# A transformer block on one core: three projection operations put on ScalarE with x loaded a block ahead, and attention with packed inverses, other shares of the powers and earlier loads of queries

**Profile.** How to read it: one execution, slowest core, us unless ns; L and a number is a source line. 1 busy time by engine, 2 the same in 40 slices (tenths; PEclk the granted TensorE clock), 3 DMA queues, 4 the chain that set the end, 5 groups by cost and what they waited for, 6 DMA issues and landing times. The chain is left out here.

```text
span 3110.2 us, 63349 instructions
## 1 busy us (share of the span) xinstructions
PE 2889.9 (93%) x25008; PEld 1333.6 (43%) x25008; DVE 2280.3 (73%) x2397; ACT 1693.4 (54%) x2096; POOL 318.1 (10%) x207
## 2 busy tenths in 40 slices
PE   6898859999999998999999997789999999999997
PEld 4777743333333333333333333334444444444443
DVE  4999978888898888888798886675555454645553
ACT  2434338888788887888788884442222222222221
POOL 2676740000000000000000000000000000000000
PEclk8999979999999999999999998899999999999999
DMA  4233342211121112220122101211010101101000
GB/s 151 84 90 91 90 116 63 65 32 29 44 72 39 29 29 63 56 59 6 46 63 70 32 19 45 97 66 41 1 41 1 41 4 38 42 1 41 1 14 14
DMA packets 161842, 149.72 MB, mean 48 GB/s; under 512 B 79648, under 2 KB 128800, under 8 KB 161568
## 3 DMA queue, kind: packets, MB, share of 16 engines
q1 hardware_dynamic: 152288, 112.27, 12.9%
q0 software_dynamic: 9280, 33.56, 3.1%
HBM read 103.84 MB, written 41.94 MB: 47 GB/s over the span
## 5 line engine op out<-in xcount | busy, mean ns | idle before, releaser
L777 ACT ACTIVATE squares<-pair_ps 128x1024 f32<-128x1024 f32 (+3 forms) x1152 | 1064.5, 962 | 235.1 <-PE pair_ps L714 211.6
L870 DVE TENSOR_TENSOR powers<-squares 128x2048 f32<-128x2048 f32 (+3 forms) x416 | 836.9, 2035 | 189.5 <-ACT squares L777 187.8
L732 PE MATMUL pair_ps<-powers,v_grp 128*32 128x512 f32 (+3 forms) x4608 | 561.0, 561 | 26.9 <-ACT squares L777 21.3
L742 PE MATMUL pair_ps<-powers,ones 128*32 128x512 f32 (+3 forms) x4608 | 558.1, 558 | 0.0
L1108 PE MATMUL ring<-hT_mid,w_gate 128*128 128x512 f16 x1536 | 359.0, 384 | 22.1 <-DVE hid L1320 12.6
L1211 ACT ACTIVATE silu<-ring,unscale 128x512 f32<-128x512 f32 x128 | 87.8, 686 | 535.7 <-PE ring L1108 535.7
L1108 PE MATMUL ring<-hT_mid,w_up 128*128 128x512 f16 x1536 | 352.6, 379 | 0.0
L1122 PE MATMUL y_ps<-w_down,kept 128*128 128x512 f16 x1536 | 340.4, 382 | 10.6 <-DVE kept L1360 10.6
L1320 DVE SCALAR_TENSOR_TENSOR hid<-ring,unscale,silu 128x512 f32<-128x512 f32 x128 | 95.8, 748 | 298.3 <-ACT silu L1211 298.3
L714 PE MATMUL pair_ps<-q_stack,k_stack 128*32 128x512 f16 (+3 forms) x4096 | 292.8, 359 | 6.2 <-ACT totals L769 5.1
L714 PEld LDWEIGHTS pair_ps<-q_stack,k_stack 128*32 128x32 f16 x4096 | 114.0, 97 | 318.6 <-issue 260.8
(11 more groups left out here) (146 smaller groups left out, 3160.7 us busy)
## 6 DMA issues: line engine op xcount, KB each, us to landing
k_stack<-qk_scr SPq DMA_DIRECT2D x112, 128.0 KB, 4.2
x_in<-in_x SPq DMA_DIRECT2D x32, 256.0 KB, 3.0
v_scr<-v_out SPq DMA_DIRECT2D x32, 256.0 KB, 2.0
qk_scr<-qk_round SPq DMA_DIRECT2D x32, 256.0 KB, 2.6
qk_scr<-qk_rest SPq DMA_DIRECT2D x32, 256.0 KB, 2.8
first_q<-qk_scr SPq DMA_DIRECT2D x64, 128.0 KB, 3.4
v_grp<-v_scr SPq DMA_DIRECT2D x32, 256.0 KB, 4.4
q_stack<-qk_scr SPq DMA_DIRECT2D x64, 128.0 KB, 3.1
```

What stands on the lines that cost most here:

```text
L732: mm = pe.matmul(sums_ps(j)[hh * D:(hh + 1) * D, 0, n0:], v_grp[:, i, hh * D:(hh + 1) * D], both(powers, st, POWBUF)[:, hh, n0:], start=(i ...
L742: mm = pe.matmul(sums_ps(j)[hh * D:(hh + 1) * D, 1, n0:], ones[:, :], both(powers, st, POWBUF)[:, hh, n0:], start=(i == 0), stop=(st == ch ...
L777: act.activation(half(squares, u, SQBUF)[:, :, n0:], score_ps(u)[:, :, n0:], ACT.Square).then_inc(squares_ready, 1)
L870: op = dve.tensor_tensor(pw[:, :, n0:], sq[:, :, n0:], sq[:, :, n0:], ALU.mult)
```

**Timings so far.**

| what | value |
|---|---|
| time, median of 3 runs | 3113.61 us (3112.78 to 3114.58) |
| profiled execution: time, span | 3111.77 us, 3110.2 us |
| busy share of the span: PE, DVE, ACT, POOL | 93%, 73%, 54%, 10% |
| 200 to 300 us (projection): busy PE, DVE, ACT, POOL; granted clock | 89.90, 94.11, 40.05, 71.38 us; 0.92 |
| 420 to 460 us (end of projection, start of attention): PE busy | 10.71 us of 40 |
| 500 to 700 us (attention): busy PE, DVE, ACT; granted clock | 195.30, 179.67, 173.46 us; 1.00 |
| 1100 to 1300 us (attention, across an end of a group): PE busy | 184.76 us of 200 |
| 1900 to 3110 us (end of attention, feed-forward): PE busy | 1141.90 us |
| projection step, from one csq on ACT (249.04) to the next (261.13) | 12.09 us |

**Reference program.**

```python
mod = (_silu(c) @ wmod).reshape(c.shape[0], 6, 1, -1)
sa, ca, ga, sb, cb, gb = (mod[:, i] for i in range(6))      # ga, gb: kept away from 0
h = _layernorm(x) * (1 + ca) + sa
q, k, v = jnp.split(h @ w_qkv, 3, axis=-1)                  # each to 16 heads of 32
q, k = apply_rope(q, cos, sin), apply_rope(k, cos, sin)
q = layernorm(q, ln_scale, ln_bias)                         # over the 32 of a head
k = layernorm(k, ln_scale, ln_bias)
a = jnp.tril(jnp.einsum('bhnd,bhmd->bhnm', q, k) ** 4)
out = jnp.einsum('bhnm,bhmd->bhnd', a / a.sum(-1, keepdims=True), v)
x = x + ga * (merge_heads(out) @ w_out)
h = _layernorm(x) * (1 + cb) + sb
x = x + gb * ffn_2to4(h, w_gate, w_up, w_down)
```

**Modification.** In the projection, the cast of hT, the cast of qkT to f16 and the normalising of x leave VectorE. ScalarE now does them: the cast of hT is a Copy, the f16 part is formed from PSUM by the same Identity with scale and bias that forms qkT, and x is normalised as x * rstd + shift, where VectorE computes the small shift. The orders of the lists are changed, x is loaded three blocks ahead instead of two, and two more steps at each end are written out.

In the attention, the denominators of a chunk (one row for each head) are packed by DMA to 128 partitions x 16 elements, inverted there, written to DRAM and broadcast back. Queries are declared free by a later score matmul instead of by the numerators, and queries are loaded first, v second and keys third. Of the 40 steps of a group whose powers VectorE and ScalarE halved, 11 remain halved. On the diagonal the corner of the squares is masked first and then squared by ScalarE, and VectorE raises only the columns to its right. Totals are taken earlier in ScalarE's list, and the two score halves come together where a bank of PSUM is swapped.

```diff
 # projection, SyncE
-                if live(s + 2):
-                    t = s + 2
-                    wait(sp, xn_ready, t - 1)
-                    sp.dma_start(x_in[par][:, :], x_v[t]).then_inc(x_loaded[par], 16)
+                for t in ((0, 1) if isinstance(s, int) and s == FIRST else (s + 3,)):
+                    if live(t):
+                        dst = t % 2 if isinstance(s, int) else 1 - par
+                        wait(sp, xn_ready, t - 1)
+                        sp.dma_start(x_in[dst][:, :], x_v[t]).then_inc(x_loaded[dst], 16)
 # projection, TensorE, before the transposes of qkn
                     wait(pe, qkT_ready, t)
+                    wait(pe, round_ready, t)
 # projection, VectorE
-                    dve.tensor_copy(hT_parts[odd][0][:, :, :], hT[:, :, :]).then_inc(hT_rounded, 1)
...
-                    dve.tensor_copy(qk_round[odd][:, :, :].rearrange("p c n -> p (c n)"), qkT[:, :]).then_inc(round_ready, 1)
...
-                    dve.tensor_scalar(xn[par][:, :], x_in[par][:, :], x_mv[:, 0:1], x_rstd[:, :],
-                                      ALU.subtract, ALU.mult).then_inc(xn_ready, 1)
...
+                    dve.tensor_scalar(x_shift[:, :], x_mv[:, 0:1], x_rstd[:, :], -1.0, ALU.mult, ALU.mult).then_inc(xshift_done, 1)
 # projection, ScalarE
+                    act.activation(hT_parts[odd][0][:, :, :], hT[:, :, :], ACT.Copy).then_inc(hT_rounded, 1)
...
+                    act.activation(qk_round[odd][:, :, :].rearrange("p c n -> p (c n)"), qkT_ps[:, :], ACT.Identity,
+                                   bias=keep["qk_bias"][:, :], scale=keep["qk_scale"][:, :]).then_inc(round_ready, 1)
...
+                    wait(act, xshift_done, t + 1)
+                    wait(act, xT_ready, t - 1)
+                    act.activation(xn[par][:, :], x_in[par][:, :], ACT.Identity, bias=x_shift[:, :],
+                                   scale=x_rstd[:, :]).then_inc(xn_ready, 1)
 # attention, shares of the powers and places in VectorE's list
-        by_act = [st for st in range(S) if st not in diagonals and steps[st][1] % 3 == 0]
+        by_act = [st for st in range(S) if st not in diagonals and steps[st][0] >= 3 and steps[st][1] % 8 == 4]
+        on_act = sorted(by_act + diagonals)
-        NORMAL_AT = [chunk_end[j] + WEIGH_LAG + 2 for j in range(NCH)]
+        PACKED_AT = [chunk_end[j] + WEIGH_LAG + 3 for j in range(NCH)]
+        NORMAL_AT = [chunk_end[j] + WEIGH_LAG + 7 for j in range(NCH)]
 # attention, TensorE: scores, numerators, order of a step
+                        if part == 0 and h == 0 and r == 0 and (st - 1 in chunk_end or st == 0 and not is_first(g)):
+                            mm.then_inc(q_free, 1)
...
-                    if hh == 0 and st in chunk_end:
-                        mm.then_inc(q_free, 1)
...
+                    late = any((s - at) % S == 0 and (swap - 2 * at) % SCOREBUF == 2 for at, swap in
+                               ((chunk_end[j] + WEIGH_LAG + 1, swap_after(j)) for j in range(NCH)))
                     scores(g, HALVES * s)
+                    if late:
+                        scores(g, HALVES * s + 1)
                     if begun:
                         numerators(of, turn - WEIGH_LAG)
-                    scores(g, HALVES * s + 1)
+                    if not late:
+                        scores(g, HALVES * s + 1)
 # attention, ScalarE
+            def corner(g, st):
...
+                act.activation(both(powers, st, POWBUF)[:, :, n0:n0 + P], both(squares, st, SQBUF)[:, :, n0:n0 + P],
+                               ACT.Square).then_inc(act_powers, 1)
...
+                    totals_here(g, u)
                     act.wait_ge(scores_ready, g * U + (u + 1))
...
+                    if u % HALVES == 1 and st - 1 in diagonals:
+                        corner(g, st - 1)
 # attention, GpSimd's queue
+            def pack(g, j):
+                par = j % 2
+                pool.wait_ge(totals_taken, g * NCH + (j + 1))
+                pool.sem_inc(dma_open, 1)
+                for h in range(HPG):
+                    pool.dma_start(den_packed[par][h * D:(h + 1) * D, :],
+                                   totals[par][h * D:h * D + 1, 1, :].rearrange("o (a b) -> o a b", b=PACK)).then_inc(packed[par], 16)
+
+            def spread(g, j):
+                par = j % 2
+                pool.wait_ge(inverse_ready, g * NCH + (j + 1))
...
+                pool.dma_start(inv_scr[par].rearrange("h (a b) -> (h a) b", b=PACK), inv_packed[par][:, :]).then_inc(inverse_stored[par], 16)
+                pool.wait_ge(inverse_stored[par], (g * (NCH // 2) + (j // 2 + 1)) * 16)
...
+                    pool.dma_start(inv_den[par][h * D:(h + 1) * D, :],
+                                   inv_scr[par, h:h + 1, :].broadcast_to([D, CHUNK])).then_inc(inverse_loaded[par], 16)
 # attention, VectorE
-                dve.reciprocal(inv_den[:, part], totals[j % 2][:, 1, part]).then_inc(inverse_ready, 1)
...
+            def invert(g, j):
+
+                dve.wait_ge(packed[j % 2], (g * (NCH // 2) + (j // 2 + 1)) * (16 * HPG))
+                dve.reciprocal(inv_packed[j % 2][:, :], den_packed[j % 2][:, :]).then_inc(inverse_ready, 1)
+
+            def normalise(g, j):
+
+                dve.wait_ge(inverse_loaded[j % 2], (g * (NCH // 2) + (j // 2 + 1)) * (16 * HPG))
...
-                op = dve.tensor_tensor(pw[:, :, n0:], sq[:, :, n0:], sq[:, :, n0:], ALU.mult)
...
+                op = dve.tensor_tensor(corner, corner, triangle[:, :].unsqueeze(1).broadcast_to([P, HPG, P]), ALU.mult)
...
+                dve.tensor_tensor(pw[:, :, n0 + P:], sq[:, :, n0 + P:], sq[:, :, n0 + P:], ALU.mult).then_inc(dve_powers, 1)
```

More of the change, by code:

```diff
@@ L229, in projection_phase @@
         xrstd_done = sem("xrstd_done")
+        xshift_done = sem("xshift_done")
         xn_ready = sem("xn_ready")
@@ L275, in steps @@
                 step(s, s % 2)
-            with eng.Fori(0, (NB - 2 - PEELED) // 2) as i:
+            with eng.Fori(0, (TAIL - PEELED) // 2) as i:
                 for b in range(2):
                     step(i * 2 + (PEELED + b), b)
-            for s in range(NB - 2, LAST + 1):
+            for s in range(TAIL, LAST + 1):
                 step(s, s % 2)
@@ L386, in step @@
                                       table[:, 1:2, HALF:D].broadcast_to([P, QKH, HALF]), ALU.mult).then_inc(parts_ready, 1)
[L387 to L390, removed]
-                    dve.tensor_copy(hT_parts[odd][0][:, :, :], hT[:, :, :]).then_inc(hT_rounded, 1)
+                if live(s + 2):
+                    t = s + 2
+                    wait(dve, x_loaded[par], dmas(t, par) + 16)
+                    wait(dve, xrstd_done, t)
+                    dve.bn_stats(x_stats[:, :], x_in[par][:, :]).then_inc(xstat_done, 1)
                 if live(s - 2):
@@ L414, in step @@
                     dve.reciprocal(hrstd[:, :], hstd[:, :]).then_inc(hrstd_ready, 1)
+                if live(s - 1):
+                    t = s - 1
+                    wait(dve, hsum_done, t + 1)
+                    wait(dve, cent_ready, t)
+                    dve.tensor_scalar(hmean[:, :], hsum[:, :], 1.0 / D, None, ALU.mult).then_inc(hmean_ready, 1)
                 if live(s + 2):
@@ L444, in step @@
                 odd = 1 - par
+                if live(s - 1):
+                    t = s - 1
+                    wait(act, v_summed, t + 1)
+                    wait(act, v_stored[odd], dmas(t, odd))
+                    act.activation(v_out[odd][:, :], v_ps[:, :], ACT.Copy).then_inc(v_ready, 1)
                 if live(s + 1):
@@ L458, in step @@
                     act.activation(csq[:, :, :], cent[par][:, :, :], ACT.Square).then_inc(csq_ready, 1)
+                if live(s + 1):
+                    t = s + 1
+                    wait(act, hT_ready, t + 1)
+                    wait(act, v_summed, t - 1)
+                    act.activation(hT_parts[odd][0][:, :, :], hT[:, :, :], ACT.Copy).then_inc(hT_rounded, 1)
                 if live(s - 3):
@@ L512, in step, with attention_phase @@
                                        hmean[:, :].unsqueeze(2).broadcast_to([P, QKH, D]), ALU.subtract).then_inc(cent_ready, 1)
+                if live(s - 3):
+                    t = s - 3
+                    wait(pool, round_ready, t + 1)
+                    wait(pool, qkT_ready, t + 1)
+                    wait(pool, rest_stored[odd], dmas(t, odd))
+                    pool.tensor_tensor(qk_rest[odd][:, :, :].rearrange("p c n -> p (c n)"), qkT[:, :],
+                                       qk_round[odd][:, :, :].rearrange("p c n -> p (c n)"),
+                                       ALU.subtract).then_inc(rest_ready, 1)
             steps(pool, step)
-def attention_phase(nc, keep, first_k, first_q, ins, qk_scr, v_scr, att_scr):
+def attention_phase(nc, keep, first_k, first_q, ins, qk_scr, v_scr, att_scr, inv_scr):
     with ExitStack() as ctx:
@@ L542, in attention_phase @@
         ones = sb("ones", [P, D])
-        inv_den = sb("inv_den", [P, CHUNK])
```

(102 more changed lines are left out.)

63 lines of the change are left out of this document (24 added, 39 removed).

**Forecast.** VectorE was taken to bound the projection, with TensorE next, and TensorE the attention. Savings of 46 us in projection steps, 3 us at the drain and 30 us in the attention sum to 79 us, giving 3035 us, range 2980 to 3085.

**Outcome.** The edit saved 3.5% of the run time.

The changed kernel takes 3005.01 us (median of 4 runs, 3000.15 to 3008.13) against 3113.56 us before: a ratio of 0.965 with a 95% interval of 0.9633 to 0.9667, 108.5 us less.

| stage, from the starts of its first matmuls | before, us | after, us | difference |
|---|---|---|---|
| setup, to the first transpose of x | 46.5 | 44.8 | -1.7 |
| projection, to the first score matmul | 406.3 | 342.6 | -63.7 |
| attention, to the start of the last denominators | 1454.3 | 1404.2 | -50.1 |
| from there to the first matmul of the feed-forward part | 17.4 | 22.0 | +4.6 |
| the rest | 1185.7 | 1184.7 | -1.0 |

The account below looks back on a forecast made before the run.

Parts of the forecast that it names:

- 46 us in the projection's steps: Projection: 1.5 us saved in each of some 31 steps, 46 us in all.
- 3 where its pipeline drains: End of the projection: about 3 us saved where the pipeline drains.
- 30 in the attention: Attention: 30 us of TensorE's 64 us idle time won by earlier query loads, earlier totals and a relieved VectorE.
- the right bound and the right successor: Projection: VectorE bounds the step before, busy 94 of 100 us; TensorE becomes the bound after the change.
- The step after the change was taken at 10.5 us: Projection: TensorE's 8.3 us of matmuls plus 2.0 us between blocks make 10.3 us; with short waits, 10.5 us.
- 2.0 us between two blocks of TensorE's matmuls: Projection: from a block's last matmul to the next block's first lie 2.0 us, mostly transposes.
- 0.2 us of short waits around VectorE: Projection: short waits around VectorE raise the expected step from 10.3 to 10.5 us.
- The step at the start: Projection: the step before the change was taken as 12.09 us.
- some 3 us: Projection: f16 cast, normalising of x and cast of hT leave VectorE, some 3 us a step, so it needs about 9.2 us.
- most of the 20 us: Attention: earlier loads of queries should take most of the 20 us TensorE idles before scores that wait for queries.
- VectorE's own gain is otherwise off the path: Attention: TensorE is the bound, so VectorE's relief, 113 us of reciprocals gone, counts only through part of TensorE's idle time.
- The forecast's way to a slower kernel: Attention: VectorE stands for packed denominators or inverses, ScalarE's corners come late; 112 us, about 3180 us; slower 0.07.

**Why the forecast was right, and which of its terms were mis-sized.**

The forecast was 3035 us, 79 us below the kernel before, from 46 us in the projection's steps, 3 where its pipeline drains and 30 in the attention. Measured were 3005.0 us, 108.5 us less: inside the forecast's range (2980 to 3085), with both large terms too small.

**The main cause: VectorE no longer sets the projection's step.** The projection fell from 406.3 to 342.6 us, 63.7 of the 111.9 us between the two traces. With only the orders of the engines' lists put back and the three operations (the cast of hT, the f16 cast of qkT, the normalising of x) left on ScalarE, the kernel took 3005.1 us and the projection 341.2 us: moving the three operations is enough, and the new orders add nothing to it. With the three back on VectorE and the new orders kept it took 3029.8 us, the projection 368.9 us. So the forecast named the right bound and the right successor, TensorE. x was loaded three blocks ahead in both of these runs, and that part was not run by itself; but VectorE stood 0.0 us for the load of x in the kernel before, so the load was not what set its step.

**The step after the change was taken at 10.5 us; it is 9.7 us** (the f16 casts on ScalarE start at 199.17 and 208.88). Two terms were too large. The forecast read 2.0 us between two blocks of TensorE's matmuls as mostly transposes. In the changed kernel the last matmul of a block starts at 203.54, the first of the next at 205.01; take off the 0.23 us that any matmul takes, and 1.24 us are transposes. In the kernel before the transposes of the gap that was read took no longer (257.82 to 259.10, 1.28 us, at a granted clock of 1.00); the other 0.75 us there were a wait for x. At every second block that wait was longer, and a lower clock followed it: a granted clock of 0.63 over 4 us after a stop of 1.94 us, and eight transposes in 1.91 us instead of 1.04. A gap read in a stage that waits holds the wait, and at a worse place the half-speed restart too, not only the work. And 0.2 us of short waits around VectorE were added, which never came: TensorE is busy 100 us of 100.

The step at the start was taken too long as well. 12.09 us is the longer of two steps that alternate (12.09 and 11.88 us between the starts of csq at 249.04, 261.13 and 273.01), and from the first transpose to that of the last block the mean step was 11.46 us. It fell to 9.53 us (355.4 and 295.3 us over 31), 60 us in all. From a mean step of 11.46 us the forecast's 10.5 would have given 30 us, not 46; that 46 came as near to 60 as it did is in part luck. The drain behind fell from 50.9 to 47.3 us, 3.6 us, as forecast.

**VectorE's busy time was not all its own.** The forecast took off "some 3 us" a step by the mean times of the three operations and left VectorE a need of 9.2 us (12.09 less their 3.09 is 9.0); measured were 7.1 us, 73.42 us of 100 in a step of 9.71. Part of its old busy time was standing. In the kernel before, the timeline of the two engines reads (start us, us):

```profile
253.99 2.15 POOL L503 TENSOR_TENSOR qk_rest<-qkT,qk_round 128x1024 f16<-128x1024 f32 x1 [0.71 <-DVE qk_round L406]
...
254.36 2.86 DVE L423 TENSOR_TENSOR qkn<-cent,hrstd 128x1024 f32<-128x1024 f32 x1
```

GpSimd's subtraction ends at 256.14, and VectorE's product, 1.23 us when alone, ends 1.08 us later. In the changed kernel it is the other way round, the one that starts second is the one that waits:

```profile
200.03 1.22 DVE L427 TENSOR_TENSOR qkn<-cent,hrstd 128x1024 f32<-128x1024 f32 x1
200.11 2.93 POOL L514 TENSOR_TENSOR cent<-rot,hmean 128x1024 f32<-128x1024 f32 x1 [0.93 <-DVE hmean L418]
```

The centring takes 1.92 us when alone. The Trainium skill, "SBUF — State Buffer", section Terms, says that VectorE and GpSimd arbitrate for one pair of ports, held for a whole instruction while the loser blocks; the trace agrees, 2.86 us instead of 1.23 for the loser. So of VectorE's 11.4 busy us in a step of 12.1, 1.1 us of qkn (2330 ns on average against 1225) were such standing. The f16 cast took 1.41 us on average then and 0.68 when it was on VectorE in the new order; normalising x took 1.35 us on average, and 0.53 when GpSimd was idle. By these comparisons some 2.6 us of the 11.4 were standing. That fits what the new order won with the operations still on VectorE: 37 us, a step of 10.4 us. But a collision was left there: normalising x now met the centring in every step.

```profile
204.98 2.70 POOL L510 TENSOR_TENSOR cent<-rot,hmean 128x1024 f32<-128x1024 f32 x1 [1.19 <-DVE hmean L427]
205.82 2.14 DVE L442 TENSOR_SCALAR xn<-x_in,x_mv,x_rstd 128x512 f32<-128x512 f32 x1
```

That timeline is of the run with the three operations back. It took 2.14 us where 0.53 us were seen in the kernel before (at 257.15, when GpSimd was idle). In the next step of the kernel before it had met the rest of qkT:

```profile
266.25 3.10 POOL L503 TENSOR_TENSOR qk_rest<-qkT,qk_round 128x1024 f16<-128x1024 f32 x1
...
267.29 2.35 DVE L429 TENSOR_SCALAR xn<-x_in,x_mv,x_rstd 128x512 f32<-128x512 f32 x1
```

Two remedies, then, for one shortage: shorter collisions give part of the time, and with the operations gone the collisions no longer set the step (the centring still takes 2.80 us on average instead of 1.92, and TensorE stays busy).

**The attention was taken at 30 us; it gave 50.1 us, and 4.6 us were lost at its end.** One half was named: with queries freed late and loaded behind the keys the kernel took 3029.7 us and the attention 24.3 us more, 20.1 us of stops in four places and the lower clock at them; "most of the 20 us" was forecast. What failed is the sentence that VectorE's own gain is otherwise off the path. It holds for the packed inverses by themselves: with the old shares of the powers, 3024.1 us with packed inverses and 3023.6 us without. It holds for the new shares by themselves: 3021.9 us with the inverses left on VectorE. (In the attention alone they are worth 7.5 and 5.6 us, and the packing loses 5 us at its end.) Together they give 3005.0 us, 18.6 us. That the two need each other is shown by these four times; the way is read from the waits and not shown by a run of its own. The inverses make room on VectorE, the new shares use it to relieve ScalarE, and ScalarE's squares are what the next scores wait for (53 us of such waits of TensorE's weight loads, 92 to 102 us in the other three). The forecast looked at VectorE and TensorE and not at the engine between them. The early queries and this pair make up 24.3 + 24.4 us of the stage's 50.1, if they add (the pair: 1428.6 to 1404.2 us). The earlier totals, which the forecast also counted on, were not run by themselves: TensorE's 9.7 us of waits for totals are gone, but little of the 50.1 is left for them.

Nor was idle time all that could be won, as the forecast had it. TensorE stood 63.9 us of the attention before and 26.8 us after (1454.3 less 1390.4 busy, 1404.2 less 1377.4), 37 of the 50 us. The other 13 us came out of time that the profile shows as busy: matmuls that followed each other more slowly, in part at a lower granted clock (0.99 over the stage before, 1.00 after). No run parts the two.

**What was feared did not come.** The forecast's way to a slower kernel was VectorE standing for the packed denominators and the spread inverses, 3.5 us in each of 32 chunks. It stood for them 9.2 us in all, in 8 places, none over 2.3 us, and ScalarE's corners stood 3.4 us for VectorE's masks. A price that was not in the forecast is the 5 us at the end of the attention: in both runs without the packing the stretch to the feed-forward part was 17.1 to 17.2 us, in all with it 21.9 to 22.1 us. It lies on GpSimd, between its last reduction and its next instruction: 9.42 us there in the changed kernel, 4.43 us in both runs without the packing. That the packing brings it is shown; by what, is not.

**What to carry to other kernels.**

Before adding up an engine's busy time as its need, compare each operation's mean with its shortest time: an operation that takes twice as long in one place as in another may be standing for another engine, and the step can then shrink by a change of order as well as by a change of engine. Average over steps that alternate before taking one of them as the step. A gap of the next bound, read while it waits, is too long by the wait, and at times by a slow restart behind it; read the pure work instead. And in a chain of three engines two changes that are worth little each can be worth more together than their sum (here 7.5 and 5.6 us of a stage alone, 24.4 together), when one makes the room that the other uses: test them as four combinations, not one by one.

**What the runs showed of the hardware.**

- A stop of TensorE can cost more than its length. In the projection a stop of 1.94 us was followed by 4 us at a mean granted clock of 0.63. In the attention 20.1 us of stops for queries came with 24.3 us of the stage, and behind one of them, which ended at 754.67, the granted clock was 0.50 to 759 us.
- When VectorE and GpSimd collide, the later of the two waits out nearly the whole of the other's instruction: 1.23 us became 2.86 us on VectorE, 1.92 us became 2.93 us on GpSimd. VectorE's sums over a head were not lengthened beside the same GpSimd work: 1.21 us beside the rest of qkT in the run with the old orders, and 1.21 us in the kernel before, where GpSimd was idle (at 257.60).
- The reciprocal of 128 x 128 elements takes 0.94 us on VectorE and that of 128 x 16 takes 0.25 us, so that packing one row a head over all partitions cuts 113.2 us of a stage to 7.7 us. For each chunk that takes four small copies, a store and four broadcasts through DRAM; TensorE shows no wait for them until the end of the stage.
